# The moments of the group normalisation move from the start of the kernel into the strips of the image before

## The chip, the cores and the metric

One core of one Trainium2 chip. The metric is the device time of the whole kernel in microseconds (us), the median of several runs. Engines are PE (TensorE), DVE (VectorE), ACT (ScalarE), POOL (GpSimd) and SP (SyncE, which here only issues transfers). PEld is PE's weight load.

## The reference

The input x is 8 images of 256 channels of 96 x 96 pixels in float32. Each image is normalised over 32 groups of 8 channels, then goes through a halo attention with 8 heads of 32 channels, blocks of 8 x 8 queries and windows of 14 x 14 keys, and is added to its input:

```
def _gn(v, G=32, eps=1e-5):
    g = v.reshape(B_, G, C_ // G, H_, W_)
    m = jnp.mean(g, axis=(2, 3, 4), keepdims=True)
    s = jnp.var(g, axis=(2, 3, 4), keepdims=True)
    return ((g - m) / jnp.sqrt(s + eps)).reshape(v.shape)
...
x = x + _L0_conv_ref(_gn(x), q_weight, kv_weight, height_rel, width_rel)
```

A group's mean and variance need the whole image: nothing of an image can be normalised before all its pixels have been read once. In `_L0_conv_ref` the queries, keys and values are matrix products of the normalised image, the logits are query times key plus relative position terms, and the output is softmax times values.

## The kernel before

**Stages.** The kernel has a first stage and then a loop over the 8 images, whose body is written out for the 12 strips t of 8 pixel rows (NB = 12), each with 13 steps s (TILES = 13). A step of PE is: `scores` (logits of one column of windows into the banks stb), some units of `maxima` (logits once more into the banks mxb, of which DVE takes the maxima, nm), one or two tasks of `PLANS[t][s]`, and `weigh` (probabilities times values into the banks pvb). The tasks make the operands of coming strips: Q, K and V the queries, keys and values of a strip two or one ahead, B the position terms, N the transposed maxima, Z and W the keys and values of the 3 rows at the strip edge of the image (EDGE). All tasks share two banks, proj, in turn: PE may start a task when ACT (proj_hi) and DVE (proj_lo) have emptied the bank of the task two before. Between tasks and strips, operands go through DRAM (k_mem, q_mem, b_mem, z_mem) by transfers that SP issues in a fixed order.

**Maxima.** PE has two banks mxb, so unit n waits until DVE has reduced unit n - 2. In a step, up to two units come before the task ("early") and the rest behind it ("late"). The table MAXIMA says that steps 3 to 5 have none, that step 8 has two early units and one late one, and that step 12 has two early ones.

**Windows.** DVE also closes each pair of block columns (`window`): a reciprocal rr and two products osc, behind step 3, 5, 7, 9 and 11 and once more at the end of the strip (w = 0 to 5). POOL adds osc to the staged input (`res_done`), writes the strip out, waits until it is written, loads the stage of a later strip, and then normalises strip t + 3 (`normalise`, three operations for each half of the channels), whose raw rows it has loaded earlier.

**The first stage.** POOL clears ks, xs, xn, knatz and bl. SP loads weights and constants, waits for POOL's clearing, loads 8 pieces keyhot, and then in a loop over all 8 images 12 chunks of 8 rows each. DVE takes `bn_stats` of each chunk, in four instructions of 384 elements, and aggregates for each image. When all images are done, PE averages means and variances over the 8 channels of a group with the matrix mean8, ACT takes a square root, and DVE writes scale and shift of all images into `table` (table_set). POOL then loads the first rows, and normalises EDGE and strips 0, 1 and 2:

```
            pool.wait_ge(zeros_set, ZEROS)
            pool.wait_ge(table_set, 1)
...
                if k == 0:
                    pe.wait_ge(xs_ready, 4)
```

The second wait is PE's: it starts the first-stage tasks (the list PRO: Z, K, Q, K, B, W, V, N, Q) when all four are normalised. After them the loop over images begins.

Of the kernel before, what the change touches and what calls it, by code (L numbers as in the profile page):

```python
# [5 lines left out]
F32 = mybir.dt.float32  # L6
# [5 lines left out]
P = 128  # L12
# [17 lines left out]
NSTAT = 6  # L30
WINDOWS = NB // 2
# [26 lines left out]

def plan(t):
    steps = [[] for _ in range(TILES)]  # L60
    top, edge = t == 0, t == NB - 2
    low = t == NB - 1
    steps[0] = [("V", 0, 3)] + ([("W", 0, 3)] if top else [])
# [15 lines left out]
PRO = [("Z", 0), ("Z", 1), ("K", 0, 0, 0), ("K", 0, 0, 1), ("K", 0, 1, 0), ("K", 0, 1, 1),  # L79
# [47 lines left out]
def build(nc, x, wq, wk, wv, relr, masks_c, keyhot_c, bhot_c, ident_c, mean8_c, out):  # L127
    ctx = ExitStack()
    with ctx:
# [15 lines left out]
        xedge = sb("xedge", [P, HALVES, HALO * SIDE], F32)  # L145
# [17 lines left out]
        table = sb("table", [P, IMGS + 1, 4], F32)  # L163
        cur = sb("cur", [P, 4], F32)

        wraw = vt[:].rearrange("p m c -> p (m c)")[:, 0:3 * HALVES * CH].rearrange("p (w c) -> p w c", w=3)
        rraw = vt[0:96].rearrange("p m c -> p (m c)")[:, 3 * HALVES * CH:3 * HALVES * CH + 4 * BLOCK * DH]
        spare = vt[:].rearrange("p m c -> p (m c)")[:, 3 * HALVES * CH + 4 * BLOCK * DH:]
        mean8 = spare[:, 0:P]
        bst = spare[:, 128:416].rearrange("p (h n e) -> p h n e", h=HALVES, e=6)  # L170
        mv = spare[:, 416:420].rearrange("p (h e) -> p h e", h=HALVES)
        mvall = spare[:, 420:452].rearrange("p (b h e) -> p b h e", b=IMGS, h=HALVES)
        stat = spare[:, 452:548].rearrange("p (k n) -> p k n", k=6)
# [31 lines left out]
        passed_pe = sem("passed_pe")  # L205
        moments = sem("moments")
        averaged = sem("averaged")
# [33 lines left out]
        N_CONST = 16 * (3 + 5 + HEADS)  # L241
        ZEROS = 6
        HEAD = 2

# [5 lines left out]
        def _(sp):  # L250
            for i, w in enumerate((wq, wk, wv)):
                sp.dma_start(wraw[:, i, :], w.rearrange("p h c -> p (h c)")).then_inc(const_in, 16)
            sp.dma_start(rraw, relr).then_inc(const_in, 16)
# [3 lines left out]
            sp.dma_start(mean8, mean8_c).then_inc(const_in, 16)  # L257
            sp.wait_ge(zeros_set, ZEROS)
# [3 lines left out]
            with sp.Fori(0, IMGS) as b:  # L262
                for n in range(NB):
                    sp.wait_ge(stat_used, b * NB + (n + 1))
                    sp.dma_start(chunk[n % NSTAT], x[b, :, :, BLOCK * n:BLOCK * n + BLOCK, :]
                                 .rearrange("h p r w -> p h (r w)")).then_inc(stat_in[n % NSTAT], 16)
# [139 lines left out]
        def _(pool):  # L406
# [81 lines left out]
            with pool.Fori(0, IMGS) as b:  # L488
# [6 lines left out]
                for t in range(NB):  # L495
                    u, far = t + 3, t + 5
                    if t == NB - 4:
                        load_edge(b1)
# [588 lines left out]
```

## Time and profile before

| | us |
|---|---|
| median of 3 runs | 5992.26 (5971.72 to 5997.35) |
| the profiled execution | 5997.18 |
| its span, first to last instruction | 5995.6 |
| PE busy in the span | 4951.6 (83%) |
| DVE busy in the span | 3670.1 (61%) |
| ACT busy in the span | 2236.8 (37%) |
| POOL busy in the span | 2198.1 (37%) |

Busy times count work and not waits. The profile's chain of work that ended last is, by share of the span, PE 57%, DVE 15%, issue 14%, DMA 7%, POOL 3%, ACT 2%: PE is the engine that most of the time hangs on, but over a tenth of it passes through DVE. "issue" is time in which an engine waited for nothing that the profile shows.

### The profile page before, as it was taken

To read this page: it belongs to the slowest core of one execution; us is meant where nothing else is said; L and a number is where in the kernel's file an instruction comes from. 1 tells how busy PE (TensorE), PEld (TensorE's weight loads), DVE (VectorE), ACT (ScalarE), POOL (GpSimd) and SP (SyncE) were. 2 spreads that over 40 slices of the span, in tenths; PEclk is the share of its full clock that TensorE was granted. 3 is DMA by queue.
4 is the path that set the end of the run, shared out by engine and by line. 5 is a ranking of instruction groups with operands and counts; after the bars stand their busy time and mean duration, and the time that the engine had idled before them with its cause. 6 is when DMAs were issued, how large, how long until landed. Compare 5 with 4: busy or idle time off the path is not lost.

```text
span 5995.6 us, 296026 instructions
## 1 busy us (share of the span) xinstructions
PE 4951.6 (83%) x125589; PEld 3498.2 (58%) x125589; DVE 3670.1 (61%) x6377; ACT 2236.8 (37%) x4706; POOL 2198.1 (37%) x2548
## 2 busy tenths in 40 slices
PE   0058888888888888888888898888888888888887
PEld 0036666666666666666666666666666666666665
DVE  5736666566666666666655665666656666566665
ACT  0024433334344443344333343433333434334333
POOL 3123343333433334243343334333342433434343
PEclk9989999999999999999999999999999999999999
DMA  7845455444545445454454545544454544545444
GB/s 253 300 120 151 130 157 153 140 140 136 153 149 152 147 132 162 131 159 145 133 163 127 149 133 153 156 137 148 131 157 135 159 144 135 163 127 158 139 141 145
DMA packets 436687, 905.46 MB, mean 151 GB/s; under 512 B 67738, under 2 KB 277602, under 8 KB 435074
## 3 DMA queue, kind: packets, MB, share of 16 engines
q1 hardware_dynamic: 359458, 653.50, 36.3%
q0 software_dynamic: 75872, 232.37, 12.4%
q8 instruction: 1034, 16.94, 1.2%
q14 instruction: 323, 2.65, 0.2%
HBM read 564.44 MB, written 321.20 MB: 148 GB/s over the span
## 4 chain that ended last, share of the span: by engine, by line
PE 57%; DVE 15%; issue 14%; DMA 7%; POOL 3%; ACT 2%; SPq 1%; DVEq 0%; POOLq 0%; ACTq 0%
PE pvb L690 14%; PE stb L672 8%; PE proj L590 7%; DVE rr L978 7%; PE proj L608 7%; PE proj L578 6%; PE mxb L651 6%; PE stb L665 5%; PE proj L560 4%; DVE nm L972 3%; DVE vt L884 3%; DMA qs<-q_mem 2%; DMA k_mem<-knat 2%; ACT qnat L788 1%; DMA bl<-b_mem 1%
## 5 line engine op out<-in xcount | busy, mean ns | idle before, releaser
L828 ACT ACTIVATE prob<-stb 128x512 f32<-128x512 f32 (+1 forms) x2496 | 1276.8, 562 | 1883.6 <-PE stb L672 1883.5
L972 DVE TENSOR_REDUCE nm<-mxb 128x2 f32<-128x448 f32 x2322 | 1350.9, 617 | 527.5 <-PE mxb L651 523.4
L512 POOL TENSOR_TENSOR ostage<-osc,ostage 128x256 f32<-128x256 f32 x576 | 415.9, 730 | 2635.0 <-DVE osc L982 2633.4
L690 PE MATMUL pvb<-prob,vt 128*32 128x64 f32 (+1 forms) x27648 | 1125.6, 247 | 80.2 <-issue 80.1
L690 PE MATMUL pvb<-prob,ones 128*32 128x64 f32 (+1 forms) x27648 | 1106.6, 244 | 78.3 <-issue 78.2
L978 DVE RECIPROCAL rr<-pvb 128x256 f32<-128x256 f32 x576 | 1008.0, 1750 | 139.5 <-PE pvb L690 136.4
L651 PE MATMUL mxb<-ks,qs 128*64 128x256 f16 x9288 | 778.2, 279 | 150.1 <-DVE nm L972 132.4
L690 PEld LDWEIGHTS pvb<-prob,vt 128*32 128x32 f32 x27648 | 714.4, 114 | 315.1 <-issue 312.6
L672 PE MATMUL stb<-qs,ks 128*64 128x128 f16 (+1 forms) x19968 | 806.0, 225 | 78.2 <-issue 78.0
L690 PEld LDWEIGHTS pvb<-prob,ones 128*32 128x32 f32 x27648 | 766.6, 113 | 92.9 <-issue 90.3
L672 PEld LDWEIGHTS stb<-qs,ks 128*64 128x64 f16 x19968 | 600.1, 114 | 368.2 <-issue 345.5
L608 PE MATMUL proj<-qs,r_hl 96*32 96x48 f16 x24832 | 476.1, 230 | 224.5 <-issue 168.5
L651 PEld LDWEIGHTS mxb<-ks,qs 128*64 128x64 f16 x9288 | 424.6, 111 | 279.8 <-DVE nm L972 240.5
L958 DVE SCALAR_TENSOR_TENSOR qnat<-proj,masks,qnat 128x384 f16<-128x384 f32 x388 | 239.8, 618 | 563.9 <-ACT qnat L815 563.9
L578 PE MATMUL proj<-xs,w_hl 128*128 128x448 f16 (+2 forms) x2460 | 503.4, 341 | 82.5 <-POOLq L462 56.7
L590 PE MATMUL proj<-w_hl,xs 128*128 128x256 f16 x4440 | 567.7, 278 | 1.1 <-issue 1.0
L608 PEld LDWEIGHTS proj<-qs,r_hl 96*32 96x32 f16 x24832 | 361.0, 105 | 329.8 <-issue 305.1
L665 PE MATMUL stb<-bl,bhot 33*64 33x512 f16 (+1 forms) x4992 | 514.5, 400 | 36.5 <-issue 34.6
L560 PE MATMUL proj<-xs,w_hl 128*128 128x104 f16 (+2 forms) x4116 | 489.5, 267 | 12.4 <-issue 9.1
L590 PEld LDWEIGHTS proj<-w_hl,xs 128*128 128x128 f16 x4440 | 409.3, 99 | 119.2 <-issue 62.6
L454 POOL TENSOR_SCALAR xs<-xn 128x832 f16<-128x832 f32 (+1 forms) x216 | 471.2, 2181 | 18.9
L467 POOL DMA_DIRECT2D ostage<-in_x x392 | 214.9, 549 | 640.7 <-DMA out_x<-ostage 623.4
(68 smaller groups left out, 4030.8 us busy)
## 6 DMA issues: line engine op xcount, KB each, us to landing
ks<-k_mem SPq DMA_DIRECT2D x588, 208.0 KB, 3.5
qs<-q_mem SPq DMA_DIRECT2D x582, 192.0 KB, 5.0
k_mem<-knat SPq DMA_DIRECT2D x196, 416.0 KB, 3.1
ostage<-in_x POOLq DMA_DIRECT2D x392, 192.0 KB, 2.9
q_mem<-qnat SPq DMA_DIRECT2D x196, 384.0 KB, 2.8
b_mem<-qnat SPq DMA_DIRECT2D x194, 384.0 KB, 3.1
out_x<-ostage POOLq DMA_DIRECT2D x384, 192.0 KB, 5.5
qs<-in_x SPq DMA_DIRECT2D x64, 768.0 KB, 6.9
```

Of the source, the lines that this page charges most:

```text
L454: nc.gpsimd.tensor_scalar(hi, padded, 1.0, None, ALU.mult).then_inc(pool_step, 1)
L560: mm = nc.tensor.matmul(o[:, :, c:c + c1], w_hl[:, 0, ws, h, P * g:P * g + P], xs[:, xslot(u), ms, h, :, c0 % NQ:c0 % NQ + c1], start=(n = ...
L578: mm = nc.tensor.matmul(bank[:, 0:cols], w_hl[:, 1, ws, h, P * g:P * g + P], px, start=(n == 0), stop=(n == 5))
L590: mm = nc.tensor.matmul(bank[:, CH * i:CH * i + CH], px, w_hl[:, 2, ws, h, :], start=(n == 0), stop=(n == 5))
L608: mm = nc.tensor.matmul(o, r_hl[:, which, :], q, start=(cls == 0), stop=(cls == 2 * BLOCK - 1), skip_group_check=True)
L651: mm = nc.tensor.matmul(o, qs[:, t % 2, h, NQ * m:NQ * m + NQ], tiles, start=True, stop=True, skip_group_check=True)
L665: nc.tensor.matmul(o[g][64 * half:64 * half + 64], bhot[64 * g:64 * g + DH + 1, m % 2, 64 * half:64 * half + 64], bl[64 * g:64 * g + DH + ...
L672: mm = nc.tensor.matmul(o[g][64 * half:64 * half + 64, h].rearrange("p r q -> p (r q)"), ks[:, GH * g + h, slot, NQ * m:NQ * m + NQ], qs[: ...
L690: mm = nc.tensor.matmul(o, v, prob[:, g, h].rearrange("p r q -> p (r q)")[:, c0:c0 + n], start=(blk == m and m % 2 == 0 and g == 0 and kin ...
L828: nc.scalar.activation(prob[:, g, :, r0:r0 + n, :], stb[g][:].rearrange("p (h r q) -> p h r q", h=GH, r=2)[:, :, r0:r0 + n, :], ACT.Exp).t ...
L972: nc.vector.tensor_reduce(nm[:, m // 6, 2 * g:2 * g + 2, m % 6], windows, axis=AX.XY, op=ALU.max, negate=True).then_inc(max_done, 1)
L978: nc.vector.reciprocal(rr[:], bank[:, 256:512]).then_inc(dve_step, 1)
```

## The change

The loop over all images goes from the first stage; there DVE now only takes the moments of image 0, whose 12 chunks SP loads right behind the weights and ahead of the other constants and of the keyhot pieces, and without waiting for POOL. POOL no longer clears ks, bl and four of five slots of xs. DVE starts when the weights are there (w_in), and no longer waits for all constants. POOL issues its first loads before the scales are known, and PE starts each first-stage task as soon as the rows that it needs are normalised.

The moments of image b + 1 are taken within image b, in 24 chunks of 4 rows. In strips t = 0 to 7 (STATS = 8), POOL issues three chunk loads, of two transfers each, and DVE takes two bn_stats behind steps 4, 8 and 12. There is one buffer, schunk, of which xedge is now a part: each load waits until DVE has used the chunk before. In strip 8, DVE aggregates in step 2; two new tasks G in steps 3 and 6 average on PE through a proj bank, ACT takes the root, and DVE writes scale and shift into `cur` in step 8, once POOL has normalised strip 11 (xs_ready) with the old ones. POOL waits for table_set in strip 9. `normalise` no longer copies from a table to cur.

```
+STATS = NB - 4
+SROWS = 4
...
-    steps[3] = [("N", 0, 1), ("B", 1, 0, 1)]
+    steps[3] = [("N", 0, 1), ("B", 1, 0, 1)] + ([("G", 0)] if group else [])
...
-    steps[6] = [("Q", 2, 0, 0)]
+    steps[6] = [("Q", 2, 0, 0)] + ([("G", 1)] if group else [])
...
+            for n in range(NB):
+                if n >= NSTAT:
+                    sp.wait_ge(stat_used, n - NSTAT + 1)
+                sp.dma_start(chunk[n % NSTAT], x[0, :, :, BLOCK * n:BLOCK * n + BLOCK, :]
...
-            nc.gpsimd.memset(ks[:].rearrange("p h s c -> p (h s c)"), 0.0).then_inc(zeros_set, 1)
-            nc.gpsimd.memset(xs[:].rearrange("p s k h m q -> p (s k h m q)"), 0.0).then_inc(zeros_set, 1)
+            nc.gpsimd.memset(xs[:, kslot(EDGE)].rearrange("p k h m q -> p (k h m q)"), 0.0).then_inc(zeros_set, 1)
...
+            def load_chunk(b, n):
+                for h in range(HALVES):
+                    pool.dma_start(schunk[:, h], x[b, h, :, SROWS * n:SROWS * n + SROWS, :].rearrange("p r w -> p (r w)"))\
+                        .then_inc(chunk_in, 16)
...
-                nc.gpsimd.tensor_copy(cur[:].unsqueeze(1), table[:, bass.ds(b, 1), :]).then_inc(pool_step, 1)
-                pool.wait_ge(pool_step, 1)
...
+                    if t <= STATS:
+                        if t:
+                            pool.wait_ge(chunk_done, c0 + 3 * t)
+                            pool.sem_inc(passed, 1)
+                        if t < STATS:
+                            load_chunk(b1, 3 * t)
+                        else:
+                            load_edge(b1)
...
+                        if t < STATS and w in (0, 2):
+                            n = 3 * t + w // 2 + 1
+                            pool.wait_ge(chunk_done, c0 + n)
+                            pool.sem_inc(passed, 1)
+                            load_chunk(b1, n)
...
-                if k == 0:
-                    pe.wait_ge(xs_ready, 4)
-                task(0, item, k, k, {"x": 4, "q": MQ, "m": 12})
+                if item[0] not in "GNB":
+                    pe.wait_ge(xs_ready, 1 if item[0] in "ZW" else 2 + item[1])
...
+                elif kind == "G":
+                    if rest[0] == 1:
+                        act.wait_ge(proj_lo, p + 1)
+                        nc.scalar.activation(stat[:, 5, :], stat[:, 4, :], ACT.Sqrt).then_inc(rooted, 1)
...
+            def chunk_moments(n, landed):
+                dve.wait_ge(chunk_in, landed)
+                for h in range(HALVES):
+                    st = nc.vector.bn_stats(bst[:, h, n, :], schunk[:, h, :])
+                st.then_inc(chunk_done, 1)
...
+                        if t == STATS and s == 2:
+                            dve.wait_ge(chunk_done, u0 + 2 * NB)
+                            dve.sem_inc(passed_dve, 1)
+                            aggregate(g0)
...
+                        if t == STATS and s == 8:
+                            dve.wait_ge(xs_ready, x0 + (5 + t))
+                            dve.sem_inc(passed_dve, 1)
+                            scales(g0, r0)
...
+                        if t < STATS and s in (4, 8, 12):
+                            n = 3 * t + s // 4 - 1
+                            chunk_moments(n, c0 + 32 * (n + 1))
```

On DVE, between step 8 and the window of step 9, the order was this (nm is the late unit of maxima of step 8, rr and osc are the window; line numbers are those of each kernel, and a row without names is a wait or an address):

```order
L949 COPY vt<-proj 64x2x256
L925 REGISTER_ALU
L931 TENSOR_TENSOR qnat<-proj,qnat 128x12x4x5
L931 TENSOR_TENSOR qnat<-proj,qnat 128x12x4x3
L970 REGISTER_ALU
L972 TENSOR_REDUCE nm<-mxb 128x2
L976 REGISTER_ALU
L978 RECIPROCAL rr<-pvb 128x256
```

and is now this:

```order
L975 TENSOR_TENSOR qnat<-proj,qnat 128x12x4x5
L975 TENSOR_TENSOR qnat<-proj,qnat 128x12x4x3
L1014 REGISTER_ALU
L1016 TENSOR_REDUCE nm<-mxb 128x2
L946 REGISTER_ALU
L948 BN_STATS bst<-schunk 128x6 x2
L1020 REGISTER_ALU
L1022 RECIPROCAL rr<-pvb 128x256
```

Two bn_stats, with a wait for their load, now stand between the last maxima of the step and the window.

On POOL, where a strip begins (here strip 0, behind the loop's head), the changed kernel has two chunk transfers ahead of the normalisation, and the copy to cur is gone:

```order
L499 UNCONDITIONAL_BRANCH
L499 ISA
L446 DMA schunk<-in_x 128x384
L446 ISA
L446 DMA schunk<-in_x 128x384
L519 ISA
L525 ISA
L451 ISA
L456 TENSOR_SCALAR xn<-xraw,cur 128x8x96
```

Before, the same place read:

```order
L488 UNCONDITIONAL_BRANCH
L488 ISA
L504 ISA
L440 ISA
L441 ISA
L441 COPY cur<-table 128x4
L447 TENSOR_SCALAR xn<-xraw,cur 128x8x96
```

On ACT, in step 6 of strip 8, the changed kernel has a square root (stat) between the queries of the step and the exponential (prob) of the next, with a load of ACT's function table on either side of it:

```order
L813 ACTIVATE qnat<-proj 128x12x4x3
L807 REGISTER_ALU
L831 ACT_TABLE_LOAD
L831 ACTIVATE stat<-stat 128x2
L857 REGISTER_ALU
L860 ACT_TABLE_LOAD
L860 ACTIVATE prob<-stb 128x512
```

Before, the exponential came right behind the queries, and the only table load of an image stood at the head of the loop.

## Rows read from the trace of the kernel before

**Rows 1.** The page: the span, and each engine's busy time, share and instructions.
```profile
span 5995.6 us, 296026 instructions
PE 4951.6 (83%) x125589; PEld 3498.2 (58%) x125589; DVE 3670.1 (61%) x6377; ACT 2236.8 (37%) x4706; POOL 2198.1 (37%) x2548
```

**Rows 2.** Timeline of the start: start us, length us, engine, line, operation [idle before].
```profile
0.98 27.83 POOL L407 MEMSET ks<- 128x33280 f16 x1 [0.29 <-POOLq L1080]
...
50.12 3.57 SPq L260 DMA_DIRECT2D ks<-in_keyhot  x8
...
62.35 0.43 DVE L867 TENSOR_SCALAR vt<-vt 128x512 f32<-128x512 f32 x1 [62.35 <-DMA ks<-in_keyhot]
...
68.16 3.78 DVE L884 BATCH_NORM_STATS2 vt<-xraw 128x6 f32<-128x384 f32 x8
...
92.84 3.78 DVE L884 BATCH_NORM_STATS2 vt<-xraw 128x6 f32<-128x384 f32 x8 [0.56 <-DVE vt L893]
...
117.47 3.78 DVE L884 BATCH_NORM_STATS2 vt<-xraw 128x6 f32<-128x384 f32 x8 [0.51 <-DVE vt L893]
```

**Rows 3.** Timeline from the averaging over groups to the loop over images.
```profile
265.20 0.58 PE L534 MATMUL proj<-vt 128*128 128x16 f32 x2 [265.20 <-DVE vt L898]
...
267.77 0.25 DVE L907 RECIPROCAL vt<-vt 128x16 f32<-128x16 f32 x1 [0.28 <-ACT vt L777]
...
269.48 0.18 DVE L916 COPY table<-vt 128x16 f32<-128x16 f32 x1
...
275.75 4.22 POOL L467 DMA_DIRECT2D ostage<-in_x  x8
279.96 0.20 POOL L441 COPY cur<-table 128x4 f32<-128x4 f32 x1
...
299.36 0.20 POOL L441 COPY cur<-table 128x4 f32<-128x4 f32 x1
...
324.02 5.04 PE L578 MATMUL proj<-xs,w_hl 128*128 128x312 f16 x18 [56.74 <-POOLq L462]
...
335.72 0.33 SPq L301 DMA_DIRECT2D k_mem<-knat  x1
...
406.91 1.28 ACT L828 ACT_TABLE_LOAD   x1
```

**Rows 4.** Groups by line and shape: count | busy us, mean ns | idle before.
```profile
L890 DVE BATCH_NORM_AGGREGATE vt<-vt 128x2 f32<-128x144 f32 x16 | 11.7, 776 | 1.2 <-DVE vt L884 0.2
L828 ACT ACT_TABLE_LOAD x8 | 10.3, 1283 | 25.1 <-issue 25.1
L651 PE MATMUL mxb<-ks,qs 128*64 128x256 f16 x9288 | 778.2, 279 | 150.1 <-DVE nm L972 132.4 <-DMA bl<-b_mem 9.7 <-issue 1.5
```

**Rows 5.** Timeline of step 9 of strip 4 of the fourth image.
```profile
2757.17 1.15 DVE L972 TENSOR_REDUCE nm<-mxb 128x2 f32<-128x448 f32 x2
...
2757.84 0.41 PE L651 MATMUL mxb<-ks,qs 128*64 128x256 f16 x4 [0.78 <-DVE nm L972]
```

**Rows 6.** Timeline from the end of strip 3 to step 6 of strip 4, same image.
```profile
2715.32 2.34 DVE L972 TENSOR_REDUCE nm<-mxb 128x2 f32<-128x448 f32 x4
...
2716.08 0.86 PE L651 MATMUL mxb<-ks,qs 128*64 128x256 f16 x8
...
2723.33 1.12 PE L608 MATMUL proj<-qs,r_hl 96*32 96x48 f16 x64 [1.72 <-DMA qs<-q_mem]
...
2729.05 0.20 POOL L441 COPY cur<-table 128x4 f32 x1
...
2736.16 1.75 DVE L978 RECIPROCAL rr<-pvb 128x256 f32<-128x256 f32 x1
...
2739.07 0.80 PE L608 MATMUL proj<-qs,r_hl 96*32 96x48 f16 x28 [1.87 <-issue]
2739.68 0.42 PE L690 MATMUL pvb<-prob,vt 128*32 128x128 f32 x8
```

**Rows 7.** Transfers by line: count, KB each, median us from issue to landing.
```profile
ostage<-in_x POOLq DMA_DIRECT2D x392, 192.0 KB, 2.9
```

More of the change, by code:

```diff
@@ L205, in build @@
         passed_pe = sem("passed_pe")
+        passed_dve = sem("passed_dve")
         moments = sem("moments")
-        averaged = sem("averaged")
+        w_in = sem("w_in")
+        gn_step = sem("gn_step")
+        chunk_in = sem("chunk_in")
+        chunk_done = sem("chunk_done")
         rooted = sem("rooted")
@@ L532, in _ @@
             pe.wait_ge(const_in, N_CONST)
-            pe.wait_ge(moments, 1)
-            nc.tensor.matmul(proj[0][:, 0:16], mean8, stat[:, 0, :], start=True, stop=True).then_inc(averaged, 1)
-            pe.wait_ge(moments, 2)
-            nc.tensor.matmul(proj[0][:, 16:32], mean8, stat[:, 1, :], start=True, stop=True).then_inc(averaged, 1)
             def bank_of(p, k):
@@ L610, in logits, with average @@
                 mm.then_inc(proj_done, 1)
+            def average(k, p, which):
+                bank = bank_of(p, k)
+                nc.tensor.matmul(bank[:, 0:HALVES], mean8[:], stat[:, which, :], start=True, stop=True)\
+                    .then_inc(proj_done, 1)
             def turn(half, p, k):
@@ L630, in task @@
                     values(EDGE, rest[1], p, k)
+                elif kind == "G":
+                    pe.wait_ge(moments, sems["g"] + rest[0] + 1)
+                    average(k, p, rest[0])
                 elif kind == "B":
@@ L876, in _ @@
             nc.vector.tensor_copy(r_hl[DH:2 * DH].rearrange("p k c -> p (k c)"), rtmp[DH:2 * DH]).then_inc(w_lo, 1)
-            half = ROWPX // 2
-            with dve.Fori(0, IMGS) as b:
-                for n in range(NB):
-                    dve.wait_ge(stat_in[n % NSTAT], b * (16 * NB // NSTAT) + 16 * (n // NSTAT + 1))
-                    for h in range(HALVES):
-                        for c in range(2):
-                            st = nc.vector.bn_stats(bst[:, h, 2 * n + c, :],
-                                                    chunk[n % NSTAT][:, h, half * c:half * c + half])
-                    st.then_inc(stat_used, 1)
-                dve.wait_ge(stat_used, b * NB + (NB + NSTAT))
-                dve.sem_inc(passed, 1)
+            part = SROWS * SIDE
@@ new lines, in _, with settle_gn @@
+            for n in range(NB):
+                dve.wait_ge(stat_in[n % NSTAT], 16 * (n // NSTAT + 1))
+                for h in range(HALVES):
+                    for c in range(2):
+                        st = nc.vector.bn_stats(bst[:, h, 2 * n + c, :], chunk[n % NSTAT][:, h, part * c:part * c + part])
+                st.then_inc(stat_used, 1)
+            dve.wait_ge(stat_used, NB)
+            gn = [0]
+            def settle_gn(ins, g0):
+                gn[0] += 1
+                ins.then_inc(gn_step, 1)
+                dve.wait_ge(gn_step, g0 + gn[0])
@@ L991, in _ @@
                         maxima(0, unit, unit)
-                task(0, item, k, k)
+                if item == ("G", 0):
+                    aggregate(0)
+                task(0, item, k, k, 0)
+                if item == ("G", 1):
+                    scales(0, 1)
+                    GN = gn[0]
+                    dve.wait_ge(zeros_set, ZEROS)
             with dve.Fori(0, IMGS) as b:
```

153 lines of the change are left out of this document (79 added, 74 removed).

## The prediction

> **What bounds the kernel now.** I read the page first, then the timeline of the first stage, then one strip of the loop, and last the groups by line.
>
> The page gives PE 83% of the span and DVE 61% [rows 1]. That share hides two stages. In the first one PE does nothing at all: its first matmul is at 265.20, the average over groups, and its first task at 324.02; the loop over the images begins at 406.91, with the table load at its head [rows 3]. The rest, 5995.6 - 406.9 = 5588.7 us for 8 images, is 698.6 us an image and 58.2 us a strip. There PE is the engine that the others wait for, except at a few places that repeat in every strip.
>
> The first stage is a single chain. POOL's clearing (27.83 us for ks alone) holds the keyhot loads back until 50.12; DVE waits for the last of them until 62.35, prepares the weights until 68.16, and then takes moments. One image costs it from 92.84 to 117.47, 24.63 us. DVE writes the scales at 269.48, POOL issues loads until 279.96, and normalises four times, until PE's start at 324.02 [rows 2, 3].
>
> In a strip the reader is to look for PE rows with an idle time in brackets. In step 9 PE's late unit of maxima waits 0.78 for DVE: DVE had the window's reciprocal and osc ahead of the two early units, which it began only at 2757.17, and the late one needs the first of these [rows 5]. So from step 8 on DVE is, for a moment, the engine that sets the time. Over the run PE's maxima wait 132.4 us for DVE [rows 4]. At a strip's beginning DVE takes four units in a row from 2715.32 and PE follows it at 2716.08, but then PE waits 1.72 for the queries that come through DRAM, at 2723.33 [rows 6]. I read the other strips of that image in the same way: all of the eight that get chunks have such idle time of PE in their first three steps, of differing length and in two or three of them short, and all have the wait of step 9.
>
> **The first stage after the change.** The relr and weight transfers are issued in the first 3 us. By the row nearest to them, 2.9 us from issue to landing for a piece of 192 KB [rows 7], and with the chunks behind them in the queue, they are there at about 7. DVE prepares the weights, 68.16 - 62.35 = 5.8 us [rows 2], and starts with moments at about 12.5. Twelve chunks take 48 x 0.47 = 22.6 us, since 8 instructions take 3.78 [rows 2], so they end at about 35, if the transfers keep up; in the kernel before they moved an image in those 24.63 us, and they have a lead of 5 us here. Then comes what ends last of two: the aggregates (2 x 0.78 [rows 4]), at 37, and the keyhot loads, for which PE waits with everything. Those are issued behind the last chunk, which waits for DVE's sixth, so from about 26 on; they took 12.2 us before (50.12 to 62.35 [rows 2]). That gives 38 to 39, and keyhot is what ends last. From the average to the scales it is 269.66 - 265.20 = 4.5 [rows 3]: scales at 44. POOL has issued its loads by then (16 at the pace of 8 in 4.22 [rows 3], from 35 on), and starts normalising at about 44.5, where it started at 279.96: 235.5 us earlier.
>
> Then the overlap of PE with POOL. EDGE and strip 0 take until the copy for strip 1, 299.36 less the issue of 4 loads, 2.2, so 297.1 - 280.0 = 17.1 us, less two copies of 0.3. PE can start the keys of strip 0 at about 61. Before, they followed Z behind 324.02, and the first key store went out at 335.72 [rows 3]. Twelve matmuls take 3.4 us (18 take 5.04) and the last copies end some 0.3 behind, so the store now goes out at about 64.7: 271 us earlier. What follows, keys and queries through SP's queue up to 406.91, is a chain of stores and loads that takes as long as before. A strip more takes POOL 13.4 us (from 299.36 to 324.02 are two with one issue of loads between, 24.7 + 2.2 over 2), so strip 1 is there at about 74, when PE gets to it, and strip 2 at 87, long before it is needed. The loop begins at about 136. **The first stage gives back 271 us, and I take 270.** Bounds: if keyhot or the first chunks land 8 us later, 262; if they hide wholly, 275. By the removed work alone it would be 7 x 24.6 = 172 for the moments of seven images, 56 for clearing and keyhot that held DVE back, and 43 for the overlap and the earlier loads: the same 271.
>
> **What the loop gets.** Each image gets 24 chunks of two bn_stats, 0.94 us at the pace of 0.47, in strips 0 to 7: 8 x 8 x 3 = 192 chunks, 181 us of DVE. Not all of it is seen.
>
> Behind step 8 the chunk stands ahead of a window that already makes PE wait 0.78 [rows 5]. PE's wait becomes 1.7. Nothing absorbs it: the keys of steps 10 and 11 and the transfers behind them move with PE. 64 x 0.94 = **60 us**. Bounds: 30, if half of the strips have a longer wait there for another cause, and 64.
>
> Behind step 12 the chunk stands ahead of the last window and of the four units at 2715.32, and PE is moved by the same 0.94 at 2716.08; but then it waits for the queries, 1.72 in this strip, and their loads don't hang on this chunk [rows 6]. The wait shrinks instead. I take 0.13 a strip for those with less idle time than this, **8 us**. Bounds: 0 and 60.
>
> Behind step 4 the chunk stands ahead of window 1, whose reciprocal starts at 2736.16 and whose osc ends about 2.2 us later. PE needs it in step 6, at 2739.68 [rows 6]: 1.3 us of cover. The chunk's pair fits into it, if the load is there. POOL issues that load where it now starts to normalise, at 2729.05, in 1.1 us, and it lands some 2.9 us behind [rows 6, 7]: 2733, with 3 us to spare. In the other strips read, the margin is of this kind or a little less. I take 0.2 a strip, **13 us**; bounds 0 and 60. POOL itself has 1.1 us more to issue there and 0.3 less to copy, and its first two adds have over 1 us of room before DVE asks for them; the waits for chunk_done name DVE work that is done some 10 us earlier, but for the third load, which waits for step 8 and then has all of steps 9 to 12.
>
> The new transfers move what the first stage moved before, 2 x 192 KB or 1.0 us of all queues at the pace of an image in 24.6 us. The first of each strip falls where q, k and b transfers already fill the queues and where PE has idle time that no engine explains (1.87 us in step 5 [rows 6]). I take a third of it, **20 us**; bounds 0 and 64.
>
> The tasks G, once an image: PE 2 x 0.58 [rows 3]; DVE aggregates 1.9 in step 2, ahead of PE's wait for the queries, so hidden; DVE's scales in step 8, eight small operations in 1.9 us (from 267.77 to 269.66 [rows 3]), which stand ahead of the window of step 9 and so are seen; ACT a square root and two table loads, 1.28 each [rows 4], 2.8 in all, of which its idle time of 1.4 before the exponential and another 1.4 or so of PE's wait in step 7 cover nearly all: 0.5. With a few tenths for two more turns of the proj banks it is 4 us an image, **32 us**; bounds 10 and 80.
>
> A rule on the table loads says more. The Trainium skill (ScalarE: Activation LUTs, What ACT_TABLE_LOAD costs) gives about 1.28 us for the load and about 1.38 for a drain, some 2.66 for each switch. The eight loads in this trace are 1283 ns each, and the one at 406.91 has no idle time in brackets [rows 3], so the row shows no drain ahead of it. By the page two switches would be 5.3 us and some 2.5 us more of an image would be seen, an estimate of 20 us over the run, within the bounds above.
>
> Sum of the loop: 60 + 8 + 13 + 20 + 32 = 133 us. Net 270 - 133 = 137. The profiled execution would take 5997.2 - 137 = 5860; it lies 4.9 above the median of the three runs, so the **median comes to 5855**.
>
> **The rivals.**
> - Nearly all is hidden (0.17). DVE's added work in a strip, 2.8 us, is an eighth of what it idles there (39% of 58.2), and PE's idle times may shrink elsewhere when PE is late at one place: the unexplained ones can be such. Then step 8 costs 30, the rest 20: 5992 - 270 + 50 = 5772. Against it: PE's instruction order is fixed, and the 0.78 in step 9 shows that nothing is in between.
> - DVE's work is seen in full (0.14). The three chunks of a strip cost 0.94 each, 181 us, the tasks G 50, the transfers 30: 261 against 270, about 5983, no change that can be told. For it: DVE has hardly an idle row between steps 6 and 9. Against it: the covers of 1.72 and 1.3 read above.
> - The first chunk of a strip comes late (0.08), the case in which it gets slower. DVE stands in step 4 until the load has landed, the window, the position terms and the maxima queue behind it, and PE gets no room in pvb. It decides when the wait is 2.1 us in each of the 64 strips beyond what I have taken (64 x 2.1 = 137): landing 5 us later than computed. At 4 us, which the queue of POOL's own stage loads and 7 us from issue would bring, it is 119 us slower than before, about 6110.
> - The first stage does not shrink as said (0.05): PE's first task still waits for something that comes late, such as keyhot behind the chunks, or the first loads of POOL. With only the seven images' moments gone, 172 - 133 = 39 us faster, about 5953.
> - The forecast as worked out (0.56).
>
> **How the numbers follow.** A measurement of this kernel tells about 0.5%, 30 us, from no change. Faster by more than that: the forecast, the first rival and most of the fourth, and a third of the second, 0.56 + 0.17 + 0.04 + 0.05, or 0.82. Within it: the rest of the second and of the fourth, 0.10. Slower: the third, 0.08. The forecast's own range comes from the bounds of its terms, not all at one end together: 5800 to 5920. The range for 8 in 10 goes down past the first rival, to 5750, and up past the fourth to the foot of the second, 5965; outside it are the third, most of the second and a little of the first, 0.18.
>
> **What the profile after would show.** PE's first task near 50 and the head of the loop near 136: the first stage is right. PE's wait for DVE in step 9 at 1.7 in strips 0 to 7, and 0.78 in strips 9 to 11: the term of step 8 is right. The wait for queries in step 2 shorter by 0.9: step 12 is hidden. DVE rows of bn_stats behind step 4 with an idle time put down to a DMA: the third rival. The strips 0 to 7 longer by 1.6 us on average, strip 8 by 4, and 9 to 11 as before: the whole sum. It would be wrong above all through a load that DVE waits for, or through idle times of PE without a named cause, that grow or shrink when the queues are busier.

## The result and the profile after

The changed kernel takes 5931.52 us (median of 7 runs, 5921.93 to 5964.73) against 5993.18: the ratio is 0.9912 with a 95% interval of 0.9886 to 0.9937, some 53 us less. (The ratio is taken over all runs; the two medians differ by 62.) The prediction had 137 us less. The profiled execution is the fastest of the seven, 5921.93, with a span of 5920.3, where that of the kernel before is 5995.6 [rows 1].

The page of the changed kernel, the lines that answer to [rows 1]:

```profile
span 5920.3 us, 297388 instructions
PE 4998.6 (84%) x125621; PEld 3521.2 (59%) x125621; DVE 3712.2 (63%) x6530; ACT 2261.6 (38%) x4730; POOL 2347.0 (40%) x2822
```

The timeline of its first stage, to be read beside [rows 2, 3]:

```profile
8.16 0.43 DVE L898 TENSOR_SCALAR vt<-vt 128x512 f32<-128x512 f32 x1 [8.16 <-DMA vt<-in_relr]
...
13.97 3.78 DVE L914 BATCH_NORM_STATS2 bst<-xraw 128x6 f32<-128x384 f32 x8
...
36.19 1.47 DVE L929 BATCH_NORM_AGGREGATE mv<-bst 128x2 f32<-128x144 f32 x2
...
45.42 0.59 PE L636 MATMUL proj<-stat,mean 128*128 128x2 f32 x2 [45.42 <-DMA ks<-in_keyhot]
...
47.72 1.28 ACT L831 ACT_TABLE_LOAD   x1 [36.66 <-DVE stat L970]
...
51.21 0.58 POOL L456 TENSOR_SCALAR xn<-schunk,cur 128x288 f32<-128x288 f32 x1 [6.28 <-DVE cur L943]
...
56.46 3.30 PE L600 MATMUL proj<-xs,w_hl 128*128 128x312 f16 x12 [9.02 <-POOLq L471]
...
67.40 6.29 PE L600 MATMUL proj<-xs,w_hl 128*128 128x448 f16 x24 [7.64 <-POOLq L471]
...
72.49 0.34 SPq L310 DMA_DIRECT2D k_mem<-knat  x1
...
143.34 1.28 ACT L860 ACT_TABLE_LOAD   x1
```

The loop over images begins at 143.3 where it began at 406.9 [rows 3]: 263.6 us given back, 270 predicted. The aggregates are done at 37.7, but PE's average waits for keyhot until 45.4, some 7 us longer than I had it, and the square root's table load now stands in the chain at 47.72.

So what was mis-sized is the loop. It took 5588.7 us before, and 5920.3 - 143.3 = 5777.0 now: 188 us more, 133 predicted. The windows view of that stretch, of the kernel before and then of the changed one (length; busy us with counts of PE, PEld, DVE, ACT, POOL; granted clock of PE as a share of full speed, DMA share, GB/s):

```profile
406.90:5995.60 5588.70, 4899.73 (x125040) 3467.74 (x125040) 3444.96 (x5898) 2215.62 (x4664) 2084.35 (x2469) 0.96 0.49 145
```

```profile
143.30:5920.30 5777.00, 4949.71 (x125072) 3492.03 (x125072) 3655.02 (x6410) 2240.35 (x4689) 2276.96 (x2748) 0.95 0.52 153
```

DVE's 210 us more are the bn_stats and the small operations. PE has 32 instructions more, yet its busy time grew by 50 us, at a mean granted clock of 0.95 for 0.96. No term of the prediction was of this kind.

Steps 8 and 9 of a strip show the term that was right. The timeline of strip 4 of the fourth image, to be read beside [rows 5]:

```profile
2586.84 1.01 DVE L948 BATCH_NORM_STATS2 bst<-schunk 128x6 f32<-128x384 f32 x2
2587.76 1.75 DVE L1022 RECIPROCAL rr<-pvb 128x256 f32<-128x256 f32 x1
2590.61 0.41 PE L681 MATMUL mxb<-ks,qs 128*64 128x256 f16 x4 [1.70 <-DVE nm L1016]
```

PE's wait for DVE was 0.78 and is 1.70 here, as forecast (1.7). But the first chunk of a strip does arrive late at times, and a new wait stands at the beginning of a strip. Timeline of step 4 in strip 5 of the first image, and of the beginning of strip 4 of the fourth:

```profile
467.63 1.02 DVE L948 BATCH_NORM_STATS2 bst<-schunk 128x6 f32<-128x384 f32 x2 [3.02 <-DMA schunk<-in_x]
...
2547.43 0.94 PE L681 MATMUL mxb<-ks,qs 128*64 128x256 f16 x8 [0.67 <-DVE nm L1016]
```

The waits view sums such rows over the run (us in total, times, longest):

```profile
PE mxb L681 <- DVE nm L1016: 252.2, 242, 4.1
...
DVE bst L948 <- DMA schunk<-in_x: 30.6, 21, 3.7
```

### The profile page after: what moved, and what is told of

Its sections match the earlier page's. It is cut to its first block, busy times and chain, and to the rows that moved or that the text cites. A ratio compares the mean times of both kernels' runs of the same rounds, so it can differ in the third digit from the quotient of the medians.

```text
span 5920.3 us, 297388 instructions
## 1 busy us (share of the span) xinstructions
PE 4998.6 (84%) x125621; PEld 3521.2 (59%) x125621; DVE 3712.2 (63%) x6530; ACT 2261.6 (38%) x4730; POOL 2347.0 (40%) x2822
## 3 DMA queue, kind: packets, MB, share of 16 engines
q8 instruction: 1034, 16.94, 1.2%
## 4 chain that ended last, share of the span: by engine, by line
PE 59%; issue 15%; DVE 14%; DMA 5%; POOL 4%; ACT 1%; SPq 1%; DVEq 1%; POOLq 0%; ACTq 0%
PE pvb L720 15%; PE stb L702 8%; PE proj L612 8%; DVE rr L1022 7%; PE proj L600 7%; PE proj L630 6%; PE mxb L681 6%; PE stb L695 5%; PE proj L582 4%; DVE nm L1016 3%; DVE bst L948 2%; DMA out_x<-ostage 1%; POOL xs L463 1%; ACT qnat L813 1%; POOL xs L465 1%
## 5 line engine op out<-in xcount | busy, mean ns | idle before, releaser
L720 PE MATMUL pvb<-prob,vt 128*32 128x64 f32 (+1 forms) x27648 | 1143.8, 250 | 106.8 <-issue 106.6
```

The lines of the kernel that those rows point to most:

```text
L720: mm = nc.tensor.matmul(o, v, prob[:, g, h].rearrange("p r q -> p (r q)")[:, c0:c0 + n], start=(blk == m and m % 2 == 0 and g == 0 and kin ...
```

## A strip in six segments

To compare kernels I cut each strip at the starts of its six window reciprocals (rr), which every profile has 576 of. The segment w0 goes from the last window of the strip before to window 0, over steps 0 to 3; w1 holds steps 4 and 5, w2 6 and 7, w3 8 and 9, w4 10 and 11, w5 step 12. The table is worked out from these rows of each profile, as means over strips 0 to 7 of the images, in us. The last two columns are the mean of strip 9, which gets no chunk, and 64 times the difference of the unrounded sums to that of G alone. The line "again" is the changed kernel profiled a second time (z3_after): a segment of the mean strip repeats within 0.2 us, a single strip such as strip 9 within some 0.7.

```
kernel                          w0     w1     w2     w3    w4    w5    sum   strip 9   x 64 over G
before                        13.48   9.97   9.48  10.18  8.20  6.46  57.8    59.0
x1_none     first stage only  13.13  10.04   9.53  10.13  8.19  6.46  57.5    58.2
y4_gonly    + tasks G         13.07   9.95   9.77  10.14  8.19  6.46  57.6    58.2        0
x3_stats    + bn_stats        12.64  10.55   8.99  11.17  8.27  7.45  59.1    58.3       96
y1_tiny     G + 8 KB loads    13.16  10.23   9.70  10.30  8.19  6.46  58.0    61.8       29
x2_loads    G + loads         13.08  11.01   9.42  10.40  8.19  6.46  58.6    61.1       63
the change                    12.66  11.19   9.26  11.25  8.22  7.44  60.0    61.3      157
again                         12.78  11.12   9.06  11.28  8.34  7.44  60.0    61.7      157
x4_steps    other steps       12.97  10.21   9.97  10.54  8.19  7.45  59.3    61.6      112
y2_sp       loads on SP       13.07  10.94   9.05  11.20  8.29  7.45  60.0    58.5      155
y3_sp_steps both              13.06  10.42   9.52  10.22  8.20  7.45  58.9    58.9       82
z1_slack    and step 2        13.06  10.71   9.41  10.19  8.20  6.46  58.0    58.5       29
```

## The experiments

All ratios are to the kernel before, with 95% intervals, and are used across chips only as ratios. Differences of two ratios are given in us of 5993; by the intervals such a difference is good to some 20 to 35 us.

**x1_none: the first stage alone.** The plan gets no tasks G, and these go:

```
-                        if t < STATS and s in (4, 8, 12):
-                            n = 3 * t + s // 4 - 1
-                            chunk_moments(n, c0 + 32 * (n + 1))
...
-                        if t < STATS:
-                            load_chunk(b1, 3 * t)
```

> Leaves out the moments of images 1 to 7: no chunk loads, no bn_stats in the loop, no tasks G; all images are normalised with the scales of image 0. What is left is the first stage of the change alone. The changed kernel's loop over images took 5777.0 us in its profile (143.3 to 5920.3), that of the kernel before 5588.7. If the whole difference of 188 us is what the moments in the loop cost, this takes 5590 + 143 = 5733 us, give or take 10, and every strip is as long as before. The rival: part of the 188 is chance between executions or a slower clock that has nothing to do with the moments; then it stays above 5750.

Measured: 0.9563 [0.9536, 0.9589], 5706.54 us on a chip on which the kernel before took 5973.11. That is 262 us of 5993 for the first stage. Against the change's 0.9912 the moments in the loop cost 0.0349, **209 us**, where 133 were predicted. The 188 of the profiles was on the low side; the changed kernel's profile is of its fastest run, 10 us below its median, which is about half of that.

**y4_gonly: the tasks G alone.** As x1_none, but with the tasks, the aggregates and the scales of strip 8.

> Leaves out the chunk loads, their bn_stats and all waits for either; the tasks G, the aggregates and the scales of strip 8 stay, on the moments of image 0. Against x1_none (0.9563) the difference is the price of G alone. The prediction had 4 us an image, 32 us, which is 0.9616; strip 8 shows it in segments of steps 8 and 9 (1.2 us in x3_stats). If the growth of strips 10 and 11 by 1 us each, in all kernels with G, comes from G too, although G is done by then, those strips stay at 60.2 and 58.7 us here.

Measured: 0.9602 [0.9568, 0.9637], **23 us** for G, 32 predicted; with the interval of this difference, about 26 us, that is no exact number, and the strips say 36. Strip 8 is 1.95 us longer, and strips 10 and 11, in which no task G exists, are longer by 1.4 and 1.2 as well. The part of the expectation that let them stay so came true; what may be behind it is the subject of z2_pad. In strip 8 the scales do stand ahead of a window, as predicted: PE's waits for DVE's maxima there rise from 1.56 to 3.06 us. They are most of what this line of the waits view gains over the run, of x1_none and then of y4_gonly:

```profile
PE mxb L668 <- DVE nm L1003: 126.5, 167, 1.9
```

```profile
PE mxb L671 <- DVE nm L1004: 138.3, 178, 1.5
```

The table loads were cheap. The timeline of ACT in step 6 of strip 8 of the changed kernel:

```profile
2812.73 0.65 ACT L813 ACTIVATE qnat<-proj 128x240 f16<-128x240 f32 x2 [0.79 <-PE proj L582]
2814.45 1.28 ACT L831 ACT_TABLE_LOAD   x1 [1.08 <-DVE stat L970]
2815.74 0.20 ACT L831 ACTIVATE stat<-stat 128x2 f32<-128x2 f32 x1
2815.97 1.28 ACT L860 ACT_TABLE_LOAD   x1
```

The second load starts 0.03 us behind the root, so no drain of 1.38 us stands between them that the row would show; both are 1283 ns. The Trainium skill (ScalarE: Activation LUTs, What ACT_TABLE_LOAD costs) puts 2.66 us on a switch; here three rows in a line take 2.8 us for two. The first one stands idle until DVE's copy is done (1.08), so the load is not made ahead of that wait.

**x3_stats and x2_loads: DVE's work and the transfers apart.** x3_stats leaves out `load_chunk` and the wait for it, x2_loads the bn_stats:

```
                 dve.wait_ge(chunk_in, landed)
-                for h in range(HALVES):
-                    st = nc.vector.bn_stats(bst[:, h, n, :], schunk[:, h, :])
-                st.then_inc(chunk_done, 1)
+                dve.sem_inc(chunk_done, 1)
```

> Leaves out the chunk loads in the loop and DVE's wait for them: bn_stats reads what lies in the buffer, so later images get wrong scales; bn_stats, POOL's waits for chunk_done and tasks G stay. Theory A: strips 0 to 7 stay at about 59.9, the kernel takes 5905 to 5925. Theory B: they fall by the 0.8 us of the transfers to 59.2, mostly between window 0 and window 2, and the kernel takes 5865 to 5885. If it is DVE's waiting for the load in step 4 alone (30.6 us in 21 waits), it falls by those 30.

> Leaves out the bn_stats of the chunks in the loop (DVE waits for each load and frees the buffer at once), so later images get scales from stale moments; loads, waits and tasks G stay. Theory A, the cost is DVE's 0.94 us ahead of windows: strips 0 to 7 fall from 59.99 to 57.8 to 58.1 us, the kernel takes 5755 to 5775. Theory B, the transfers themselves cost where the queues are full, by PE's idle time without a named cause in steps 4 to 7, 0.8 us a strip: strips stay near 58.6 and the kernel takes 5790 to 5810.

Measured: x3_stats 0.9766 [0.9735, 0.9798], x2_loads 0.9751 [0.9717, 0.9786]. None of the expected ranges had it. Over G alone, the bn_stats cost 0.0164, **98 us** (81 predicted), and the loads 0.0149, **89 us** (20 predicted); with G's 23 the sum is 211, against 209 measured for the whole. So the costs add up within the noise, and the loads are the term that failed: 98 can't be told from 81, but 89 can from 20.

The segments say where. bn_stats: w3 and w4 grow by 1.1 (step 8, predicted 0.94); w1 grows by 0.6 and w2 gives 0.8 back, so the chunk of step 4 is hidden as long as its load isn't late; w5 grows by 1.0, of which w0 gives back only 0.4. That is 0.56 a strip or 36 us for step 12, predicted 8. Loads: w1 grows by 1.06, w2 gives 0.35 of it back and w3 grows by 0.27, and strip 9, which has no chunk, grows by 2.9.

**y1_tiny: the same transfers with a twenty-fourth of the bytes.**

```
-                    pool.dma_start(schunk[:, h], x[b, h, :, SROWS * n:SROWS * n + SROWS, :].rearrange("p r w -> p (r w)"))\
+                    pool.dma_start(schunk[:, h, 0:16], x[b, h, :, SROWS * n, 0:16])\
```

> As x2_loads (no bn_stats of chunks, stale moments), but each chunk transfer moves 16 elements a partition and not 384, 8 KB and not 192: the same number of POOL instructions, queue entries and pieces, a twenty-fourth of the bytes. x2_loads took 0.9751 of the kernel before and x1_none 0.9563. Theory B1, the bytes cost (DVE waits for them in step 4, 0.75 us a strip, and PE's other transfers and its program wait behind them): the ratio falls to 0.963 or less. Theory B2, the issue costs (POOL is 1.1 us later at each strip's start and its longer program stalls it, 3 us in strip 9): it stays at 0.972 to 0.976.

Measured: 0.969 [0.9643, 0.9737]: between the two. Of the loads' 89 us, 53 are still there with hardly any bytes, and 37 go with them, a difference barely beyond its interval of 35. The strips agree: 29 us are left of 63 in the 64 strips with chunks, and strip 9 is as long as with full loads, 61.8, another 28 us in eight images. The waits of DVE for the load, of x2_loads and then of y1_tiny:

```profile
DVE rr L1020 <- DMA schunk<-in_x: 48.1, 19, 4.5
```

```profile
DVE rr L1020 <- DMA schunk<-in_x: 12.2, 11, 2.5
```

About half of what remains with small loads is in strip 9, and it comes from POOL's own issuing. These rows show how. The timeline of POOL and DVE in the changed kernel, fourth image:

```profile
2853.73 0.55 POOL L476 DMA_DIRECT2D ostage<-in_x  x1 [6.78 <-DMA out_x<-ostage]
2856.57 1.74 POOL L476 DMA_DIRECT2D ostage<-in_x  x3 [2.28 <-issue]
...
2877.89 2.15 POOL L533 TENSOR_TENSOR ostage<-osc,ostage 128x256 f32<-128x256 f32 x3
...
2878.75 0.49 DVE L1026 TENSOR_TENSOR osc<-pvb,rr 128x128 f32<-128x128 f32 x2 [2.14 <-POOL ostage L533]
...
2879.83 0.62 PE L681 MATMUL mxb<-ks,qs 128*64 128x256 f16 x4 [2.88 <-DVE nm L1016]
...
2880.38 0.66 PE L720 MATMUL pvb<-prob,vt 128*32 128x128 f32 x8
...
2883.92 1.16 DVE L1016 TENSOR_REDUCE nm<-mxb 128x2 f32<-128x448 f32 x2 [2.55 <-PE mxb L681]
```

and the same place in x1_none:

```profile
2737.95 2.35 POOL L476 DMA_DIRECT2D ostage<-in_x  x4 [6.05 <-DMA out_x<-ostage]
...
2759.60 1.43 POOL L525 TENSOR_TENSOR ostage<-osc,ostage 128x256 f32<-128x256 f32 x2
...
2761.25 0.49 DVE L1013 TENSOR_TENSOR osc<-pvb,rr 128x128 f32<-128x128 f32 x2
...
2762.33 0.41 PE L668 MATMUL mxb<-ks,qs 128*64 128x256 f16 x4 [0.41 <-DVE nm L1003]
...
2762.67 0.43 PE L707 MATMUL pvb<-prob,vt 128*32 128x128 f32 x8
```

In strip 9 POOL normalises the edge rows too and has no room left. With the chunk loads in its program it stands idle for 2.28 us without a cause in the middle of four issues, its adds come late, DVE waits 2.14 with osc, and PE behind it 2.88. The changed kernel spends 21.8 us in 21 such idle times at this line, x1_none 2.9 us in 9. The idle time of 2.28 comes once in an image, in seven of the eight, with full loads and with small ones; with no loads on POOL it is not there.

PE pays twice. Its granted clock is 0.50 of full speed, the lower of its two levels (1.2 and 2.4 GHz), from 2880 to 2883, right behind the wait, and 1.00 before it and after: eight of the same matmuls take 0.66 us there and 0.43 in x1_none. The windows view of strip 9 of the fourth image, of y4_gonly and then of y1_tiny:

```profile
2752.71:2810.63 57.92, 50.39 (x1310) 35.89 (x1306) 35.74 (x62) 22.70 (x48) 25.78 (x30) 0.97 0.48 143
```

```profile
2775.70:2838.09 62.39, 53.72 (x1310) 38.26 (x1306) 35.65 (x61) 22.68 (x48) 25.77 (x30) 0.89 0.44 132
```

As means over the eight images PE is busy 50.9 us of this strip in y4_gonly at a clock of 0.956, and 52.9 in y1_tiny at 0.914.

**y2_sp: the loads on SP.** The bodies of `load_chunk` move to SP, behind load_q, load_b and store_q:

```
                     for g in range(GROUPS):
                         load_q(nxt, g, q0 + 16 * (t + 2))
+                    if t < STATS:
+                        load_chunk(3 * t)
...
                     load_b(nxt, 1, n0 + 16 * (2 * t + 4))
+                    if t < STATS:
+                        load_chunk(3 * t + 1)
```

> Computes everything; the chunk loads are issued by SP, the first of a strip behind the queries' loads at its beginning, the others behind its stores and loads of steps 5 and 9; POOL's program is as long as without chunks. The changed kernel stands at 0.9912 of the kernel before. If the price of the loads is their late landing in step 4 and POOL's stalls, 0.975 to 0.980, with no idle time of DVE for schunk and strip 9 back from 61.3 to 58.3 us. If it is the bytes as such, wherever they are issued, 0.987 to 0.992; and it may turn out slower if SP's transfers for keys and queries stand behind a wait for DVE.

Measured: 0.9856 [0.9818, 0.9894], 34 us less than the change, between my two ranges and nearer to the one in which the bytes cost wherever they are issued. Strip 9 is back at 58.5, at a clock of 0.960, which is 23 us of it. DVE never waits for a load. But strips 0 to 7 are as long as with the change: w1 and w2 are 0.46 shorter and w0 is 0.41 longer. So in those strips the loads cost as much on SP, 155 - 96 = 59 us over the bn_stats alone, as on POOL, 61. The longer w0 is not PE's wait for the queries, 9.8 us over the run for 6.1 with the change; PE's idle time without a named cause grows there by 0.27 a strip, at a clock of 0.963 for 0.977. That the first load is in the way of what comes through the queues at that time is likely and not shown.

**x4_steps, y3_sp_steps, z1_slack: where DVE takes the chunks.** x4_steps only replaces (4, 8, 12) by (5, 9, 12), and y3_sp_steps does that to y2_sp. z1_slack takes the third chunk in step 2 of the next strip:

```
+                        if t < STATS and s in (5, 9):
+                            n = 3 * t + (5, 9).index(s)
...
                             task(t, item, p0 + at(t, item), at(t, item), g0)
+                            if 1 <= t < STATS and item == ("K", 2, 0, 1):
+                                chunk_moments(3 * t - 1, c0 + 32 * 3 * t)
```

and loads chunk 3t behind the first key store of the strip.

> Computes everything; the three chunks of a strip are taken behind steps 5, 9 and 12 and not 4, 8 and 12, so each stands behind a window and not ahead of it. If a chunk costs what it does because the window and the two early maxima behind it are late and PE waits for them, step 9 gives back its 1.0 us and step 5 up to 1.0, so strips 0 to 7 are 58.0 to 58.9 and the kernel takes 5795 to 5855. The rival, DVE's work costs its 0.94 wherever it stands between steps 4 and 9, since DVE has no room there: 5915 to 5935, no change.

> Computes everything; y2_sp with the chunks behind steps 5, 9 and 12 as in x4_steps (0.9819). If both savings are of different causes they add up: 0.966 to 0.972. If the step was only worth something because the load was late in step 4, it is as y2_sp less the 1.0 us a strip of step 8 alone, 0.972 to 0.976.

> Computes everything. Loads on SP as in y3_sp_steps, but the chunks are taken behind steps 5 and 9 and, in the next strip, in step 2 between the keys and the position terms, where DVE idles 2.4 us in the strip that was read; none stands ahead of the last window of a strip. y3_sp_steps took 0.9758. If the chunk behind step 12 costs 1.0 us, of which 0.43 come back as a shorter wait for the queries, this gains 0.5 us in 64 strips, 35 us: 0.968 to 0.972. The rival, step 2 is no better since its queue has the position terms and their stores behind it: 0.974 to 0.978.

> The changed kernel as it is, once more, for a comparison with z1_slack on the same chip. It took 0.9912 [0.9886, 0.9937] of the kernel before; 0.987 to 0.994 is expected, and z1_slack below it by 0.02.

Measured: x4_steps 0.9819 [0.9789, 0.9849], y3_sp_steps 0.9758 [0.9723, 0.9793], z1_slack **0.9645** [0.962, 0.9669], and on its chip the change again at 0.9902 [0.9878, 0.9927], as expected. x4_steps lies between its two ranges: w3 gives back 0.7 of 1.1 there, and 1.0 only in y3_sp_steps. That one is at the worse end of its second range, so the two savings don't add up in full. z1_slack beats the changed kernel by 0.0257, 154 us, and computes all of it; it lies 26 us above G alone. Its segment w3 is 10.19 and w4 8.20, as without moments: a chunk behind the window of step 9 costs nothing. The timeline of its strip 5, fourth image:

```profile
2578.15 1.74 DVE L1033 RECIPROCAL rr<-pvb 128x256 f32<-128x256 f32 x1
...
2580.33 1.15 DVE L1027 TENSOR_REDUCE nm<-mxb 128x2 f32<-128x448 f32 x2
...
2581.94 0.60 DVE L1027 TENSOR_REDUCE nm<-mxb 128x2 f32<-128x448 f32 x1
2582.46 1.00 DVE L959 BATCH_NORM_STATS2 bst<-schunk 128x6 f32<-128x384 f32 x2
2583.59 1.16 DVE L1027 TENSOR_REDUCE nm<-mxb 128x2 f32<-128x448 f32 x2
```

The bn_stats fill the 1.05 us that DVE stands idle ahead of the maxima of step 10 in x1_none, same strip:

```profile
2549.30 1.16 DVE L1003 TENSOR_REDUCE nm<-mxb 128x2 f32<-128x448 f32 x2 [1.05 <-PE mxb L668]
```

In y3_sp_steps the step 12 chunk still had its 1.0 in w5; in z1_slack it is gone. That the gain over y3_sp_steps, 0.0113 or 68 us, is about twice the 35 that I gave w5 is nearer to the 53 us between them in the strips' table (82 to 29): w0 did not grow by what step 12 had been said to get back. And as z1_slack moves every byte and computes everything for 26 us over G alone (interval some 26), little of the loads' 89 us can be a price of the bytes as such; most of it hangs on where the loads are issued and who waits behind them.

**z2_pad: what PE's idle time without a cause is.** Every profile has some 30 places in an image at which PE stands idle for 0.6 to 5 us and no engine and no transfer is named. They are at places that come back from image to image, though not every place has an idle time in every image (30 to 37 of them in x1_none). I had read one of them as slack.

```
+                for _ in range(64):
+                    pe.sem_inc(passed_pe, 1)
```

> x1_none (no moments in the loop, stale scales) with 64 increments of a semaphore more on PE at the head of each image. It asks what PE's idle time without a named cause is. In x1_none it comes in 31 to 37 places an image, the same in all images, and at distances of 123 to 126 recorded matmuls or multiples of it. If these are the ends of pieces in which the program reaches PE (128 matmuls with 128 weight loads each), all places move up by 32 matmuls behind the insertion, from 2 pvb matmuls into a group to the stated 32 earlier, and the distances stay. If they come from a wait in the program or from the queues being busy at that time, they stay at the same operation. The time itself: some 5 us an image more for the increments or less, 5710 to 5760.

Measured: 5847.8 us in a single run, more than expected; the increments stand at the head of the loop, where PE's idle time grew from 4.5 to 14.4 us an image, 0.15 us for each, 79 us in all; the rest of the growth is not accounted for. The places are what was asked. The row behind the idle time in step 7 of strip 4, of x1_none and then of z2_pad (a task B has two groups of 64 matmuls, and x28 means that 28 recorded ones were left of the group):

```profile
1778.61 0.80 PE L617 MATMUL proj<-qs,r_hl 96*32 96x48 f16 x28 [2.09 <-issue]
```

```profile
1832.47 1.14 PE L617 MATMUL proj<-qs,r_hl 96*32 96x48 f16 x62 [1.36 <-issue]
```

Ahead of the idle time stand 34 recorded matmuls of the group in x1_none and 2 in z2_pad; in strip 2 they are 46 and 14, in strip 11 35 and 3. The place moved up by 32 each time, and 32 matmuls with their 32 weight loads are 64 instructions, as many as were put in. The distances between such places, in recorded matmuls, are 124, 125, 250, 375, 980. Counted with the weight loads and with PE's waits and increments, which are records of the trace as well, they are 256, 512, 768, 1536 and 2048: in x1_none 250 of 266 lie within one of a multiple of 256, and nearly all of the others span the jump back to the loop's head. PE's program thus reaches it in pieces of 256 instructions, and PE stands idle where a piece ends and the next isn't there. The page's queue table fits: queue q8, of the kind "instruction", moved 1034 packets and 16.94 MB, 16.4 KB a packet, and x1_none has 261,348 records of PE, 65 bytes each.

The tasks G add 14 such records to an image, and y4_gonly has the places behind strip 8 seven matmuls further up than x1_none. In strip 10 PE's idle time without a named cause then rises from 4.0 to 5.4 us, which is as much as the strip grows. Strip 11 grows through PE's busy time, by 0.9 at a mean clock of 0.972 for 0.996. That the moved places bring about either is argued from this and was not tested apart.

## Why the prediction was wrong, step by step

- **The first stage gives back 270 us**: right, 262 by x1_none. The chain and its order held; keyhot landed 7 us later than the estimate, for which the prediction's own bound was 262, and a table load came into the chain.
- **Step 8, 60 us**: right. 1.03 in w3 and 0.08 in w4 of x3_stats, 71 us in 64 strips, and all but all of it vanishes when the chunk goes behind the window.
- **Step 12, 8 us**: the mechanism was half right, the size was not. It cost 36. The rule was that the wait for the queries shrinks by what PE is late. w0 shrank by 0.43. In x1_none only 0.31 of a strip's idle time in w0 is named as a wait for the queries; the rest, 1.54, has no named cause and is by z2_pad mostly of the program's supply; in x3_stats the named part is gone, 0.04, and the rest shrank by only 0.17. I had taken the one strip with a named wait of 1.72 [rows 6] for all.
- **Step 4, 13 us**: hidden as said in x3_stats (w1 and w2 together -0.18). With real loads DVE waited for some of them, 30.6 us in all; this belongs to the next term. The rival in which the first chunk comes late was there in kind, at 0.5 us a strip and not 2.1.
- **The transfers, 20 us**: this is the step that failed. They cost 89, beyond the bound of 64. The prediction took a third of their 1.0 us in the queues and put POOL's issue at nothing, since the first two adds had over 1 us of room in the strip that was read. The runs show 53 us that are there with hardly any bytes and 37 that go with the bytes. Of the 53, 28 are in strip 9: POOL has no room there, stands idle for 2.28 us in the middle of its issues, and in about half of the images PE waits 2 to 4 us behind DVE and then runs at the lower clock. With the loads on SP this is gone. The prediction had said that strip 9 would be as before; it is 2.3 us longer. The rest is spread over strips 0 to 7, where full loads cost as much on SP as on POOL, 59 us for 61; its way is open.
- **The tasks G, 32 us**: 23, within the noise of it. The scales ahead of a window are part of it, 1.5 us an image of PE's wait. What was not foreseen is that strips 10 and 11 are longer too, perhaps because the instructions that G adds move the ends of all pieces behind them. That the sum comes near is partly luck.
- **The chances**: the direction and the range (5750 to 5965) held, the range because it was wide: the median lies above 5920, the upper end of the forecast's own range. The likeliest case did not come: the gain is 39% of the one forecast.

PE's busy time had no term in the prediction. It grew by 50 us in the loop, at a lower mean clock. Over the whole span it is 4951.0 in y4_gonly, 4960.0 with the bn_stats alone, 4984.8 with small loads and 4984.9 with full ones, 4993.9 with bn_stats and the loads on SP. So it comes with the loads, whoever issues them and however small they are. The clock goes with it: y4_gonly has 112 stretches at 1.2 GHz, 509 us in all, and y1_tiny 134, 592 us. 16 of the 34 us between these two are in strip 9, behind the waits shown above. The other 18 are spread; strip 3, for one, is busy 0.8 us longer at 0.944 for 0.956.

What stays open: what the loads change in strips 0 to 7, on POOL or on SP, that makes PE stand idle or run at the lower clock more often. That POOL's idle time of 2.28 us is the end of a piece of its program, too, is only argued, from PE's case. How the bytes make a chunk cost 0.58 us of w1 beyond DVE's wait was not taken apart further; PE's unnamed idle time in w1 is 1.92 us in y4_gonly, 1.9 in y1_tiny and 2.3 in x2_loads and in the change, but 1.97 in y2_sp, whose loads of full size are issued at other times.

## What to carry to other kernels

Extra work for an engine that others wait for is placed by the wait it would lengthen: here the same bn_stats cost 1.1 us ahead of a window whose maxima PE waits for, and nothing behind it. Idle time counts as slack only if a wait is named and what it waits for doesn't move with the work; read it over all strips, not in one. A transfer has three prices, the issue on its queue's engine, the landing that somebody waits for, and what it does to the others in the queues; the first was put at nothing here and cost the most in a strip that has no chunk at all. So look for the strip in which the issuing engine has no room left. And a wait of PE can cost more than its length, when the clock falls behind it.

## What the hardware showed that I had not expected

- PE's idle time put down to "issue" is mostly its program coming in: some 450 us of 5706 in x1_none in places 0.6 us and longer, 1.7 us each, nearly all at multiples of 256 instructions from one to the next. The grid is fixed in the program; which of its points show an idle time differs somewhat from image to image.
- The tasks G, 14 PE instructions in an image, move those places by 7 matmuls in all later strips; strips 10 and 11 are longer by 1.4 and 1.2 us with them.
- Behind a wait of 2.88 us PE's granted clock was 0.50 for 3 us, and eight matmuls took 0.66 us for 0.43. In strip 9 this makes PE's busy time 2 us longer, beside the wait itself.
- An increment of a semaphore on PE took 0.15 us.
